# A recommendation tower on one core: products of pairs in strips of 32 columns, with new places for ids and buffers

## The diff under test

The products are taken sample by sample: 26 stationary columns, 26 moving ones, each sample of a group of four in its own strip of 32 PSUM partitions. A tile's products now fill one `psG` tile in two halves with a semaphore each; ScalarE copies the first half and VectorE the second, each with one instruction over 122 partitions. Both halves come behind the picks and the next tile's transposes. The ids of the first four picks get buffers of their own, and later ids are sent for by SyncE instead of ScalarE. The ring of one-hot matrices grows from 4 to 7, several buffers now lie in space that they share with others, and the last block goes in two parts instead of three.

```diff
-RING = 4
+RING = 7
-USED = 4 * NW - (NW - NF + 1)
+OUT = NF - 1
+USED = 3 * NW + OUT
-LAST_PARTS = [(0, 2), (2, 1), (3, 1)]
+LAST_PARTS = [(0, 3), (3, 1)]
...
-        h1 = dots[:, 0:O1 * BLK].rearrange("p (o s) -> p o s", o=O1)
-        feats_h2 = sb("feats_h2", [P, PT, BLK])
+        h1 = [dots[:, o * BLK:(o + 1) * BLK] for o in range(O1 - 1)] + [pairs_flat[:, 0:BLK]]
+        feats = dots[0:PW, (O1 - 1) * BLK:(O1 - 1 + PT) * BLK].rearrange("p (k s) -> p k s", k=PT)
+        h2 = pairs_flat[:, BLK:2 * BLK].rearrange("p (a n) -> p a n", a=2)
...
         def drain_tile(eng, name, i, t, copy):
             for n in range(FOURS):
                 s = fills(i)["tile", t, n][0]
-                drain(eng, name, i, ("tile", t, n), copy, emb_f[:, n * FOUR:(n + 1) * FOUR, t, :],
-                      bank[s][:, :].rearrange("d (f s) -> d f s", s=P))
+                drain(eng, name, i, ("tile", t, n), copy,
+                      emb_f[:, n * FOUR:(n + 1) * FOUR, t, :].rearrange("d f s -> d s f"),
+                      bank[s][:, :].rearrange("d (f s) -> d s f", s=P))
...
-                for q in samples:
-                    end = min(NW * q + NW, USED)
-                    at = q % 2 * (NF - 1)
-                    last = copy(dots_j[NW * q:end, :, g:g + 16].rearrange("p j g -> p g j"),
-                                psG_half[s][NW * q:end, :, at:at + NF - 1])
-                last.then_inc(G_out[s], 1)
+        def drain_dots(eng, i, t, half, G_out, copy):
+            s = wait_full(eng, i, G_before(i, t), half)
+            g = t * GROUPS + HALF * half
+            copy(dots_j[0:USED, :, g:g + HALF],
+                 psG_four[s][0:USED, HALF * half:HALF * half + HALF, 0:OUT].rearrange("p g j -> p j g")
+                 ).then_inc(G_out[s], 1)
...
             load_dense(0)
-            for i in range(1, NB):
-                sp.wait_ge(dense_used, i)
-                load_dense(i)
+            for i in range(NB):
+                for n in range(WIDE, SOON if is_last(i) else NPICK + WIDE):
+
+                    sp.wait_ge(hot_made, hot_count(i, hot_at(n - WIDE + 1) - 1))
+                    load_wide(sp, *divmod(i * NPICK + n, NPICK))
...
-            def products(i, t, part):
-
-
-                for n in part:
-                    s = G_slot(i, G_before(i, t) + n)
-                    for k in range(16):
-                        for half in range(2):
-                            at = (4 * (16 * n + k) + 2 * half) * NW
-                            two = emb[:, t, at:at + 2 * NW]
-                            to = min(2 * NW, USED - 2 * NW * half)
-                            last = nc.tensor.matmul(
-                                psG_half[s][2 * NW * half:2 * NW * half + to, k, 0:2 * (NF - 1)],
-                                two[:, 0:to],
-                                two.rearrange("d (q f) -> d q f", q=2)[:, :, 1:NF],
-                                start=True, stop=True)
-                    last.then_inc(G_full[s], 1)
+            def products(i, t, half):
+
+                s = G_slot(i, G_before(i, t), half)
+                for k in range(HALF * half, HALF * half + HALF):
+                    for q in range(4):
+                        at = (4 * k + q) * NW
+                        last = nc.tensor.matmul(psG_four[s][NW * q:NW * q + OUT, k, 0:OUT],
+                                                emb[:, t, at:at + OUT], emb[:, t, at + 1:at + NF],
+                                                start=True, stop=True)
+                last.then_inc(G_full[s][half], 1)
...
-                    products(i, t, FIRST)
                     if t < TILES - 1:
                         if not last:
                             for n in KEPT_AT[t]:
                                 pick(i, n)
                         if not ends(i, t):
                             turn_tile(i, t + 1)
-                        if not last:
-
-                            for n in KEPT_AT[t]:
-                                copied(i, "pick", n)
-                    products(i, t, SECOND)
+                    products(i, t, 0)
+                    products(i, t, 1)
```

More of the change, by code:

```diff
@@ L144, in full_count @@
         return i * in_block(fills(i)[what][0], True) + before(i, what, True) + 1
-    G_TILE = GROUPS // 16
+    G_TILE = 1
+    HALF = GROUPS // 2
     TURNS = [[list(range(a, a + 4)), list(range(a + 4, a + 7))] for a in range(1, NF - 5, 7)]
@@ L184, in hot_count @@
         return i * HOTS + n + 1 + AHEAD
-    def ids_buffer(pick):
-        return pick % WIDE
     def ids_count(i, pick):
[L190 to L194, removed]
+        return i * (NPICK // WIDE) + pick // WIDE + 1
+    assert NPICK % WIDE == 0 and KEPT == 4
     def slot(t, n):
@@ L226, in build @@
         dots_j = dots[:, :].rearrange("p (j g) -> p j g", j=NF - 1)
-        h1 = dots[:, 0:O1 * BLK].rearrange("p (o s) -> p o s", o=O1)
         pairs = sb("pairs", [P, 4, PAIRS])
-        feats_h2 = sb("feats_h2", [P, PT, BLK])
[L231 to L235, removed]
+        pairs_flat = pairs[:, :, :].rearrange("p q n -> p (q n)")
+        h1 = [dots[:, o * BLK:(o + 1) * BLK] for o in range(O1 - 1)] + [pairs_flat[:, 0:BLK]]
+        feats = dots[0:PW, (O1 - 1) * BLK:(O1 - 1 + PT) * BLK].rearrange("p (k s) -> p k s", k=PT)
+        h2 = pairs_flat[:, BLK:2 * BLK].rearrange("p (a n) -> p a n", a=2)
+        wd_second = dots[:, 0:H1]
+        last_in = dots[:, H1:H1 + 2 * H2]
         b2_row, w3_row = emb_f[:, NF, 0:2, :], emb_f[:, NF + 1, 0:2, :]
@@ L259, in build, with ids_of @@
                for f in range(NPICK)]
+        spare = sb("spare", [P, BLK])
+        first_ids = [a.bitcast(I32) for a in (
+            spare[0:RW, :], wd[0:RW, :], dense_sb[0:RW, :, :].rearrange("p q g -> p (q g)"),
+            wp_flat[0:RW, 2 * H1:3 * H1])]
+        zeros = emb[:, TILES - 1, 0:BLK]
+        def ids_of(i, pick):
+            return first_ids[pick - SOON] if ahead(i) else ids_wide[0:RW, pick % WIDE, :]
         bank = [psum(f"bank{s}", [P, BLK]) for s in range(4)]
@@ L263, in build @@
         psG = [a[:, :].rearrange("p (k c) -> p k c", c=P) for a in psG_all]
-        psG_half = [a[:, :].rearrange("p (g c) -> p g c", c=2 * NW) for a in psG_all]
+        psG_four = [a[:, :].rearrange("p (g c) -> p g c", c=NW) for a in psG_all]
         const_in = sem("const_in")
@@ L276, in build @@
         wide_in = [sem(f"wide_in{w}") for w in range(WIDE)]
+        first_in = [sem(f"first_in{n}") for n in range(KEPT)]
         rows_in = [sem(f"rows_in{s}") for s in range(SLOTS)]
@@ L282, in build @@
         bank_out = [sem(f"bank_out{s}") for s in range(4)]
-        G_full = [sem(f"G_full{s}") for s in range(2)]
+        G_full = [[sem(f"G_full{s}_{half}") for half in range(2)] for s in range(2)]
         G_out_act = [sem(f"G_out_act{s}") for s in range(2)]
@@ L301, in drain_tile, with wait_full @@
                 s = fills(i)["tile", t, n][0]
-                drain(eng, name, i, ("tile", t, n), copy, emb_f[:, n * FOUR:(n + 1) * FOUR, t, :],
-                      bank[s][:, :].rearrange("d (f s) -> d f s", s=P))
-        def drain_dots(eng, i, t, part, samples, G_out, copy):
-            for n in part:
[L307 to L310, removed]
-                for q in samples:
-                    end = min(NW * q + NW, USED)
-                    at = q % 2 * (NF - 1)
-                    last = copy(dots_j[NW * q:end, :, g:g + 16].rearrange("p j g -> p g j"),
-                                psG_half[s][NW * q:end, :, at:at + NF - 1])
-                last.then_inc(G_out[s], 1)
+                drain(eng, name, i, ("tile", t, n), copy,
+                      emb_f[:, n * FOUR:(n + 1) * FOUR, t, :].rearrange("d f s -> d s f"),
+                      bank[s][:, :].rearrange("d (f s) -> d s f", s=P))
+        def wait_full(eng, i, use, half):
+            s = use % 2
+            eng.wait_ge(G_full[s][half], i * on(s, G_USES) + on(s, use + 1))
+            return s
+        def drain_dots(eng, i, t, half, G_out, copy):
[4 more added lines that the diff above has]
+                 ).then_inc(G_out[s], 1)
         def drain_pairs(eng, i, part, half, G_out, copy):
@@ L320, in drain_pairs @@
             for n, banks in enumerate(TURNS):
-                use = G_turn(i, part) + n
-                s = use % 2
-                eng.wait_ge(G_full[s], i * on(s, G_USES) + on(s, use + 1))
+                s = wait_full(eng, i, G_turn(i, part) + n, half)
                 for k, j in enumerate(banks[half]):
@@ L335, in drain_feats @@
                       bank[s][0:PW, 0:4 * groups])
-            use = G_back(i, part)
-            s = use % 2
-            eng.wait_ge(G_full[s], i * on(s, G_USES) + on(s, use + 1))
+            s = wait_full(eng, i, G_back(i, part), half)
             at = half * 2 * groups
@@ L346, in drain_layers, with load_wide @@
                 s = fills(i)[part, "one", o][0]
-                drain(eng, name, i, (part, "one", o), relu, h1[:, o, 0:samples],
```

(90 more changed lines are left out.)

2 lines of the change are left out of this document (removed).

## What the kernel has to compute

```python
e = jnp.stack([tbl_0[ids[:, 0]], ..., tbl_25[ids[:, 25]]], axis=1)
combined = jnp.concatenate([dense[:, None, :], e], axis=1)            # 2048 x 27 x 128
interactions = jnp.einsum('bnd,bmd->bnm', combined, combined)
z = jnp.concatenate([dense, interactions[:, triu_i, triu_j]], axis=1)
h = jnp.concatenate([z, dense], axis=1)                               # 2048 x 607
h = jnp.maximum(h @ W_top1 + b_top1, 0.0)                             # 512
h = jnp.maximum(h @ W_top2 + b_top2, 0.0)                             # 256
y = h @ W_top3                                                        # 1
```

## Where the time went without the edit

| | before |
|---|---|
| time, median of 3 runs | 441.44 us (437.94 to 444.66) |
| time of the profiled execution | 440.8 us |
| its span | 439.0 us |
| TensorE matmuls busy | 378.6 us (86%) |
| VectorE busy | 290.0 us (66%) |
| ScalarE busy | 185.8 us (42%) |
| GpSimd busy | 266.1 us (61%) |
| granted TensorE clock, mean | 0.967 |

### Profiler output for the unedited kernel

One profiled execution on the slowest core, in us unless ns is written; L12 is line 12 of the kernel. 1 busy time (PEld: TensorE's weight loads), 2 busy tenths in 40 slices (PEclk: granted clock), 3 DMA queues, 4 the chain that ended last, 5 costly groups with the idle time before them and its releaser, 6 DMA issues.

```text
span 439.0 us, 9404 instructions
## 1 busy us (share of the span) xinstructions
PE 378.6 (86%) x3534; PEld 298.8 (68%) x3534; DVE 290.0 (66%) x582; ACT 185.8 (42%) x295; POOL 266.1 (61%) x260
## 2 busy tenths in 40 slices
PE   7648279899999999899999998999999988978590
PEld 3436167778866778778747787787667877867580
DVE  2749279798832899688616897988338957263521
ACT  2516423365724152646604433557342427243420
POOL 6778518777777547677777277777775577700000
PEclk9969769999999999999999999999999999999987
DMA  7988623323222333233222334333223322200000
GB/s 201 266 204 230 167 60 89 99 69 84 75 54 79 69 82 105 73 97 75 55 63 66 85 97 97 72 76 81 51 75 81 83 49 57 53 10 0 2 1 0
DMA packets 18874, 36.57 MB, mean 83 GB/s; under 512 B 6351, under 2 KB 7119, under 8 KB 18832
## 3 DMA queue, kind: packets, MB, share of 16 engines
q0 software_dynamic: 8192, 16.79, 16.1%
q10 hardware_dynamic: 8236, 12.60, 11.0%
q1 hardware_dynamic: 2404, 6.56, 5.5%
HBM read 35.92 MB, written 0.01 MB: 82 GB/s over the span
## 4 chain that ended last, share of the span: by engine, by line
PE 70%; DMA 9%; DVE 6%; issue 6%; ACT 4%; SPq 1%; ACTq 1%; DVEq 0%
PE bank L681 15%; PE bank L683 14%; PE psG L705 13%; PE bank L765 10%; PE bank L773 6%; PE bank L691 5%; PE psG L731 4%; DMA ids_wide<-ids_p 4%; DMA pairs<-tbl 3%; DVE dots L533 3%; DMA w_sb<-w 2%; ACT emb L399 2%; PE bank L715 2%; DVE onehot L551 2%; ACT dots L399 1%
## 5 line engine op out<-in xcount | busy, mean ns | idle before, releaser
L390 POOL DMA_INDIRECT rows<-tbl,idx x256 | 265.8, 1038 | 118.0 <-issue 75.3
L551 DVE TENSOR_SCALAR onehot<-ids_wide,const 125x512 fp32r<-125x512 int32 x336 | 146.6, 489 | 28.5 <-DMA ids_wide<-ids_p 19.0
L681 PE MATMUL bank<-onehot,hi 125*128 125x512 f32 x336 | 137.0, 408 | 28.1 <-DVE onehot L551 24.8
L683 PE MATMUL bank<-onehot,lo 125*128 125x512 f32 x336 | 133.2, 396 | 0.0
L399 ACT COPY emb<-bank 128x512 f32<-128x512 f32 x72 | 73.8, 1102 | 129.7 <-PE bank L683 118.5
L681 PEld LDWEIGHTS bank<-onehot,hi 125*128 125x128 f32 x336 | 64.4, 192 | 51.9 <-DVE onehot L551 22.1
L533 DVE COPY dots<-psG 32x416 f32<-32x416 f32 x64 | 56.9, 888 | 29.9 <-PE psG L705 27.1
L705 PE MATMUL psG<-emb 128*58 128x52 f32 (+1 forms) x2048 | 64.7, 220 | 11.3 <-ACT emb L399 5.3
L683 PEld LDWEIGHTS bank<-onehot,lo 125*128 125x128 f32 x336 | 64.6, 192 | 12.1
L705 PEld LDWEIGHTS psG<-emb 128*58 128x58 f32 (+1 forms) x2048 | 62.0, 135 | 15.8 <-issue 12.1
L399 ACT COPY dots<-psG 32x416 f32<-32x416 f32 x64 | 56.2, 878 | 27.4 <-PE psG L705 24.6
(11 more groups left out here) (35 smaller groups left out, 163.9 us busy)
## 6 DMA issues: line engine op xcount, KB each, us to landing
ids_wide<-ids_p ACTq DMA_DIRECT2D x40, 256.0 KB
rows<-tbl,idx POOLq DMA_INDIRECT x256
dots<-tbl SPq DMA_DIRECT2D x5, 448.0 KB
dense_sb<-dense SPq DMA_DIRECT2D x4, 256.0 KB, 2.7
wp<-w_pairs ACTq DMA_DIRECT2D x1, 702.0 KB
dots<-tbl SPq DMA_DIRECT2D x1, 560.0 KB
pairs<-tbl SPq DMA_DIRECT2D x1, 560.0 KB
w_sb<-w ACTq DMA_DIRECT2D x1, 512.0 KB
```

The costliest lines, as they stand in the source:

```text
L390: pool.indirect_dma_start(rows[slot(t, n)][:, k, :], None, tables[GATHERED[n * FOUR + k]], bass.IndirectOffsetOnAxis(idx[:, i * TILES + t, ...
L551: nc.vector.tensor_scalar(onehot[:, n % RING, :], ids_wide[0:RW, ids_buffer(pick), :], row_no[chunks(pick)][:, k:k + 1], None, ALU.is_equa ...
L681: nc.tensor.matmul(out[:, :], hi[f][:, k, :], onehot[:, hot % RING, :], start=(k == 0), stop=False)
L683: nc.tensor.matmul(out[:, :], lo[f][:, k, :], onehot[:, hot % RING, :], start=False, stop=(k == CHUNKS[f] - 1)).then_inc(hot_free, 1)
```

## On the chip

The edit cost 4.5% of the run time.

The kernel after the change takes 459.81 us (458.26 to 464.14, 4 runs) against 441.99 us for the kernel before: a ratio of 1.045, with a 95% interval of 1.034 to 1.056. It is slower.

What follows compares the result with a forecast made beforehand. TensorE was taken to bound the kernel where the change acts, busy 82.1 of 86 us in a middle block. The terms summed as 441 - 9 - 9 - 14 = 409 us, with 8 in 10 between 380 and 452.

Steps and rivals of the forecast that it cites:

- If the pitch follows the columns, a tile costs the same 4.1 us: Products in TensorE's middle blocks: 256 passes with half the columns cost a tile the same 4.1 us, so 0 us change.
- The rival: Products: a pass costs 32 ns whatever its width, 16 tiles add 66 us, kernel ends at 475 us; slower had 0.18.
- The other terms: Savings of 9 us in three blocks, 9 us from first picks' identifiers, and some 14 us in the last block.
- the 3 us a block: Middle block: of 3.9 us TensorE idle time, 3 expected back through wider, covered copies; 9 us in three blocks.
- 14 were foreseen: Last block: two parts instead of three and single copies take some 14 of 23 idle us; the loosest term.
- 9 us were to come from ids that arrive sooner: Start: own buffers for the first picks' identifiers mostly remove two transfers of 8.50 and 3.71 us on the chain, 9 us.
- Still about 0.9 us: Copies: each engine's four dots copies per tile at 0.89 us become one wider copy, by estimate still about 0.9 us.

## Looking back

### Why the prediction was wrong

The main cause: with the products taken sample by sample, in passes half as wide and twice as many, TensorE works off its instructions faster than they are brought to it. It ran 128 passes (256 instructions) in 2 us and then stood still for 1.5 to 2 us, 38.2 us in the whole kernel where the same entry was 3.6 us before. All 24 of these breaks end 1.2 to 1.6 us after a 16 KB packet of instructions has come in. Five runs agree. The narrow products put alone into the kernel before made it 478.3 us, with 35.9 us of such idle time; taken out of the kernel after, with the number and shape of the passes as before, they left 412.9 us and no such break ahead of the products (the results overwrite each other in that run). With 13 instead of 26 moving columns it took 464.8 us in its one run, and the breaks stayed. With a tile's two halves apart again, picks between them, the kernel took 451.3 us, but the idle time was still 35.0 us. With an estimated 55.7 us of matmul work added in the same rows, in a few long instructions, the kernel took 463.5 us, 3.7 us more than without it, and the breaks closed (0.9 us left ahead of the narrow passes).

Point by point:

- **"If the pitch follows the columns, a tile costs the same 4.1 us ... I take the same, so 0 us."** This is the step that failed. As a statement on the matmuls it was right, even cautious: a pass now starts 16 ns after the last one instead of 32, and the busy time of the products fell from 64.7 to 57.6 us. But a tile's time was taken from matmuls alone, and twice as many passes are twice as many instructions. At 3.4 to 4.2 us for each 256 of them, as the bursts followed one another, a tile's 512 took some 7 to 8 us where tiles follow one another, however short each pass is.
- **The price of the step.** With all else as in the kernel after, the narrow width cost 46.3 us of span (457.1 against 410.8). TensorE's idle time grew by 39.5 us of it (42.5 to 82.0), 38.2 of them the breaks, and its busy time by 6.8 us (368.3 to 375.1). The products' own busy time gave 4.6 us back, but the layers' first transposes grew from 14.4 to 20.6 us, the dense part of the first layer from 17.6 to 21.2 us and the picks by 3.5 us. The transposes at the end of the first block ran at a granted clock of 0.69, against 1.00 with the width undone.
- **The rival: "a pass costs its 32 ns whatever its width", 475 us.** Near in time by luck, wrong in mechanism: within a burst a pass costs 16 ns, and with slow work between the bursts the kernel keeps that speed. Nothing in the forecast asked how fast instructions arrive, and the range ended at 452 us.
- **The other terms: 9 + 9 + 14 = 32 us.** These are the copies and picks of the first three blocks, the earlier ids, and the last block. Their sum came out, in part by luck: without the narrow width the kernel gains 31.0 us (28.2 in the spans below), but one term was not there, and another was larger. The ends of the second-layer matmuls of the first three blocks, and the span, show it:

| | first block ends | second | third | whole span |
|---|---|---|---|---|
| before | 145.4 | 238.2 | 331.3 | 439.0 |
| after, width undone | 142.1 | 231.7 | 320.9 | 410.8 |
| after | 155.1 | 257.0 | 356.8 | 457.1 |

The three earlier blocks gained 3.2, 3.3 and 3.8 us with the width undone, as the 3 us a block foresaw, and the last block 17.9 us where 14 were foreseen; which of the edits gave that was not tried. That leaves nothing for the start, where 9 us were to come from ids that arrive sooner. The ids did get their own buffers, but one of their transfers is on the chain for 23.66 us, from 9.4 to 33.1 us, where the chain of before had ids come in at 27.3 and again at 56.5 us. The DMA engines were 79% busy in the first 60 us in both kernels, and the tables are loaded then; that the ids waited behind the tables is the likely reading and was not tried.

- **Copies.** "Still about 0.9 us" for one wide copy: it took 0.59 us on VectorE and 0.51 us on ScalarE. Whether this gave anything by itself was not tried.

### What to carry to other kernels

Count instructions as well as columns: when matmuls are made smaller, read from the trace how long 256 of TensorE's instructions take to run, weight loads included, and compare it with the spacing at which the trace shows them arriving (3.4 to 4.2 us here, mostly 3.7 to 4.0). The wide products stood just at that limit without a gap: 256 passes in 7.67 us are 3.84 us for 256 instructions. Idle time whose cause is "issue", in equal bursts that don't match the program's own steps, is the sign of it; the times of the instruction queue's packets, if the trace has them, show it directly, and a test is to put long matmuls between the short ones and see whether they come nearly free.

### What the hardware showed that was not expected

A row of narrow passes ran at 16 ns a pass with 26 moving columns and with 13 alike (128 passes in about 2 us, at a granted clock of 0.69 and 0.68), so at this size the columns no longer set the pitch. Right behind long matmuls, at the full granted clock, it was 13.5 ns (102.23 to 103.96 us for 128 passes in the run with added work): without the breaks, the 256 narrow passes of a tile would by estimate take 3.5 us instead of the 4.1 us of before.

Long slow stretches did not give a larger store of instructions. In the second block some 30 us of picks and transposes precede the first row of products, and yet TensorE stopped after 207 of its passes, or 414 instructions, for 1.33 us, until a packet that started only 2 us after that row had begun was in. The Trainium skill, in "Runtime: NRT & Kernel Launch", section "Instruction fetch mechanics", says that instructions are refilled in 16 KiB blocks of 256 while the current one is executed, that TensorE's store holds 2048, and that crossing a block's boundary is mostly hidden. The trace agrees on the block (0.80 MB in 49 packets, breaks 256 instructions apart) and on the refill during execution (packets that start 1.0 to 1.7 us into a burst). It does not show a store of 2048, and the boundaries were not hidden here: they cost 38.2 us.

The breaks also cost clock. In the 15 us of products at the end of the first block the granted clock was 0.69 of full speed, a mixture of TensorE's two levels (1.2 and 2.4 GHz), with matmuls busy for half of the time; with the width undone the same products ran at 1.00, and the transposes behind them took 2.87 instead of 4.11 us. After and undone (window, us, busy times as above, granted clock, DMA share, GB/s):

```profile
112.90:127.95 15.05, 7.65 (x515) 6.62 (x513) 1.28 (x2) 1.29 (x3) 11.39 (x13) 0.69 0.24 59
```

```profile
109.50:117.20 7.70, 7.70 (x258) 7.64 (x257) 1.28 (x2) 1.23 (x3) 5.87 (x7) 1.00 0.21 55
```
